# Start of a three-layer transformer kernel on eight cores: one transfer for the own tile, the identity and the norm weights, other transfers moved, values before queries and keys, more filler

## The chip, the cores and the metric

One Trainium2 chip, eight cores, one program on all of them. The time of a run is the device time of the slowest core, in microseconds (us). Engines: TensorE (PE for its matmuls, PEld for its weight loads), VectorE (DVE), ScalarE (ACT), GpSimd (POOL), SyncE (SP). SP and ACT also issue transfers (DMAs) from queues of their own. A time such as "8.86 us" is counted from the start of that core's span.

## The reference

`x` is 4 x 256 x 256 (batch, tokens, D = 256), fp32.

```
x = x + 0.5 * ffn(layernorm(x))        # stage 0
x = x + gated_linear(layernorm(x))     # stage 1
x = x + 0.5 * ffn(layernorm(x))        # stage 2, the same weights

ffn(x): h = rmsnorm(x, ln1_w)
        q, k, v = h @ wq, h @ wk, h @ wv             # 16 heads of 128
        x = x + softmax(causal(q k' / sqrt(128))) v @ wo
        h = rmsnorm(x, ln2_w)
        x + top-6-of-16 experts(h) + shared expert(h)
gated_linear(x): elu + 1 features, running sums over tokens, @ W_out
```

## The kernel before

Each core owns one 128-token tile of one batch row (`OWN` = 1) and computes tile 0, the "past" tile, beside it, since attention needs its keys and values. Layer norm and rms norm are merged into one scale (`both_norms`), found on DVE by seven steps (`rsqrt`) on single columns. Every fp32 operand is split into a rounded high part and a rest (names ending in `h` and `l`), and a product runs as three passes, low x high, high x high, high x low. ACT (L500) or POOL (L441, for the pieces in `POOL_ROUNDS`) makes the high part of a weight piece, POOL always makes the rest (L446).

Weights arrive in 104 pieces in the order of the list `ORDER`, all issued by SP (L427) into a staging buffer, mostly 128 rows of 2 KB. The first four are the roots of the attention: `qk 0` (queries and keys of head 0), `wv 0` (values of heads 0 and 1), `qk 1`, `qk 2`. POOL rounds and splits pieces 0 and 1, ACT rounds pieces 2 and 3 (`START, POOL_START = 4, 2`), each in the order of its own program, which is fixed: an engine that waits holds back all that stands behind it.

The start of the program, around the change:

* SP issues tile 0 (`X`, L416), then the pieces. ACT issues the own tile (L502), the identity and the norm weights `lnw` (both L504, both counted on one semaphore `ld_first`), the mask and the sums matrix (L506, `ld_const`), and then waits for `ld_first` before its first instruction (L508).
* DVE waits for both tiles, takes their statistics (L986, L989), the seven steps for both (L387 to L402), and the two shifts (L993).
* ACT makes both centred tiles `Z` (L619), PE turns them with the identity (`transpose_z`, L1132, four 128 x 128 blocks), ACT rounds the turned blocks times `lnw` to `hT` high (`hT_high`, L489), DVE makes `hT` low (`hT_low`, L721).
* PE runs filler matmuls on zeros (`keep_warm`, L1118, 128 x 512): 15 ahead of the transposes, 5 behind them. Then `project_qk(0)` (12 matmuls of 256 columns, L1078), which waits for the four `hT` high blocks, `project_v(0, 0)` (6), `project_qk(1)` (12), and `scores(0)` (L1179, six matmuls), the first attention scores.
* DVE's masked minimum of the scores (L758) needs the mask; the sums matrix is used only in stage 1, and POOL rounds it (L468) behind the first four pieces.

The lines that set the fillers and the order:

```
pe.wait_ge(zeroed, 1)
keep_warm(15, bank[0])
pe.wait_ge(ld_first, 16 * 2)
transpose_z(0, 0)
transpose_z(0, 1)
keep_warm(5, bank[0])
```

## Time and profile before

| | |
|---|---|
| median of 3 runs | 267.9 us (267.44 to 268.9) |
| the profiled execution's own time | 267.91 us |
| its span, slowest core (core 6) | 266.1 us |
| spans of the eight cores | 263.2 to 266.1 us |
| PE busy, core 6 | 253.3 us, 95% of the span |
| DVE, ACT, POOL busy | 74%, 59%, 64% |
| DMA | 32.29 MB, mean 121 GB/s |
| chain that ended last | PE 60%, DVE 24%, ACT 7%, DMA 3%, issue 2%, POOL 2% |

The own time of the execution is 1.8 us longer than the longest span: it holds what lies around the program. The granted clock is a share of TensorE's full clock of 2.4 GHz; 0.50 is 1.2 GHz. Rows of a timeline merge equal neighbours ("x15"), and the duration is from the first start to the last end.

### The profile page before, as it was taken

Reading aid. Unit: us, or ns where it says so; the run is one execution under the profiler, and the core shown is the slowest. Engines: PE = TensorE matmul, PEld = TensorE weight load, DVE = VectorE, ACT = ScalarE, POOL = GpSimd, SP = SyncE. Lnnn points to the kernel's source line nnn. Section 1 sums busy time; section 2 is a strip of 40 time slices with the busy share of each in tenths; the row PEclk is TensorE's granted clock in tenths of the full one; section 3 lists DMA queues with packets and bytes.
Section 4 is the critical chain, followed back from the end, with each engine's and each line's share of the span. In section 5 each row is a group of like instructions: output and inputs, shape, how many; then the busy total and the mean of one; then the engine's idle time right before and its main releaser. Section 6 shows DMA issues by size and latency. Waiting matters only on the chain.

```text
span 266.1 us, 5565 instructions; the slowest of 8 cores (263.2 to 266.1 us)
## 1 busy us (share of the span) xinstructions
PE 253.3 (95%) x1843; PEld 231.6 (87%) x1847; DVE 197.8 (74%) x704; ACT 157.9 (59%) x405; POOL 171.1 (64%) x142
## 2 busy tenths in 40 slices
PE   8699999999998989999999998989999999999995
PEld 2397999999997679999999984588999999599995
DVE  4558888787877599555488988668888888578553
ACT  1549868787855467665547724136677776265551
POOL 1637899999965079999415825021999996067550
PEclk9799999999999999999999999999999999999999
DMA  5954558676454136686522330000455435223000
GB/s 129 299 160 134 151 150 227 174 190 175 117 159 127 67 118 154 184 226 171 177 81 80 120 121 0 2 11 28 120 159 160 118 121 154 87 60 118 2 0 20
DMA packets 16011, 32.29 MB, mean 121 GB/s; under 512 B 1904, under 2 KB 2672, under 8 KB 15984
## 3 DMA queue, kind: packets, MB, share of 16 engines
q1 hardware_dynamic: 15264, 31.41, 41.0%
q10 hardware_dynamic: 720, 0.53, 0.7%
q8 instruction: 15, 0.25, 0.4%
q14 instruction: 12, 0.10, 0.1%
HBM read 31.80 MB, written 0.13 MB: 120 GB/s over the span
## 4 chain that ended last, share of the span: by engine, by line
PE 60%; DVE 24%; ACT 7%; DMA 3%; issue 2%; POOL 2%; ACTq 0%; DVEq 0%
PE bank L1078 40%; PE bank L1223 5%; ACT bank L530 4%; PE bank L1179 4%; DVE QK L740 3%; PE bank L1286 3%; DVE work L775 3%; DMA lnw<-ln_dram 3%; PE bank L1118 2%; PE bank L1190 2%; DVE bank L758 2%; DVE Vl L729 2%; DVE Cl L793 2%; PE bank L1095 2%; DVE work L856 2%
## 5 line engine op out<-in xcount | busy, mean ns | idle before, releaser
L446 POOL TENSOR_TENSOR ring_l<-raw,ring_h 128x512 fp32r<-128x512 f32 (+1 forms) x82 | 115.3, 1421 | 56.3 <-ACT ring_h L500 54.8
L500 ACT ACTIVATE ring_h<-raw 128x512 fp32r<-128x512 f32 (+1 forms) x67 | 45.2, 693 | 0.0
L1078 PE MATMUL bank<-ring_h,hT 128*128 128x256 f32 (+1 forms) x200 | 35.9, 301 | 0.0
L530 ACT ACTIVATE bank<-bank,nmax 128x256 f32<-128x256 f32 (+1 forms) x48 | 19.7, 410 | 25.7 <-DVE nmax L758 25.7
L849 DVE SCALAR_TENSOR_TENSOR work<-work,bank 128x192 f32<-128x192 f32 (+2 forms) x54 | 15.7, 332 | 20.3 <-ACT work L585 20.2
L446 POOL TENSOR_TENSOR kept_l<-raw,kept_h 128x768 fp32r<-128x768 f32 (+3 forms) x18 | 29.8, 1663 | 0.7
L1078 PEld LDWEIGHTS bank<-ring_h,hT 128*128 128x128 f32 x200 | 30.2, 189 | 0.0
L1078 PE MATMUL bank<-hT,ring_h 128*128 128x256 f32 x192 | 28.7, 286 | 0.0
L1078 PE MATMUL bank<-kept_h,hT 128*128 128x384 f32 (+3 forms) x144 | 28.2, 317 | 0.0
L1118 PE MATMUL bank<-zeros 128*128 128x512 bf16 x81 | 24.8, 436 | 1.4 <-DVE zeros L982 1.2
L1078 PEld LDWEIGHTS bank<-hT,ring_h 128*128 128x128 f32 x192 | 25.8, 195 | 0.0
L1179 PE MATMUL bank<-QK 128*128 128x128 f32 (+1 forms) x144 | 24.9, 298 | 0.2 <-DVE QK L748 0.2
L1078 PEld LDWEIGHTS bank<-kept_h,hT 128*128 128x128 f32 x144 | 23.5, 188 | 0.0
L740 DVE TENSOR_TENSOR QK<-bank,QK 128x512 fp32r<-128x512 f32 (+2 forms) x48 | 20.7, 460 | 3.3 <-ACT QK L521 3.3
L1078 PE MATMUL bank<-ring_l,hT 128*128 128x256 f32 (+1 forms) x100 | 22.3, 304 | 0.9 <-DVE Vl L729 0.9
L592 ACT ACTIVATE PT<-bank 128x384 fp32r<-128x384 f32 (+1 forms) x27 | 12.6, 466 | 16.9 <-PE bank L1286 16.8
L585 ACT ACTIVATE work<-bank,half_rstd 128x384 f32<-128x384 f32 (+2 forms) x27 | 14.8, 553 | 12.5 <-PE bank L1078 11.4
L441 POOL TENSOR_SCALAR ring_h<-raw 128x512 fp32r<-128x512 f32 x15 | 9.4, 626 | 17.4 <-PE bank L1078 11.2
L775 DVE TENSOR_SCALAR work<-bank,rinv 128x256 f32<-128x256 f32 (+1 forms) x48 | 19.6, 436 | 1.1
L521 ACT ACTIVATE QK<-bank 128x512 fp32r<-128x512 f32 (+1 forms) x32 | 17.4, 544 | 5.1 <-PE bank L1078 5.0
L1078 PE MATMUL bank<-hT,ring_l 128*128 128x256 f32 x96 | 19.9, 288 | 0.0
L758 DVE CUSTOM_DVE_ANT_0 bank<-bank,mask 128x256 f32<-128x256 f32 (+1 forms) x48 | 17.7, 396 | 2.7 <-PE bank L1179 2.6
(161 smaller groups left out, 614.6 us busy)
## 6 DMA issues: line engine op xcount, KB each, us to landing
raw<-att_dram SPq DMA_DIRECT2D x68, 256.0 KB, 3.1
raw<-gu_dram SPq DMA_DIRECT2D x18, 384.0 KB, 3.4
raw<-dn_dram SPq DMA_DIRECT2D x10, 384.0 KB, 3.3
raw<-gu_dram SPq DMA_DIRECT2D x4, 256.0 KB, 3.0
raw<-dn_dram SPq DMA_DIRECT2D x2, 256.0 KB, 3.5
raw<-gu_dram SPq DMA_DIRECT2D x1, 368.0 KB, 3.8
raw<-gu_dram SPq DMA_DIRECT2D x1, 352.0 KB, 6.0
mask<-mask_dram ACTq DMA_DIRECT2D x1, 192.0 KB, 7.7
```

The source lines that it names most:

```text
L446: nc.gpsimd.tensor_tensor(lo, raw_place(n), hi.bitcast(F32), ALU.subtract)\
L500: nc.scalar.activation(place(piece)[0], raw_place(n), ACT.Copy).then_inc(act_rounded, 1)
L521: nc.scalar.activation(QKh[:, 512 * (g % 2):512 * (g % 2) + qkn], qk_bank(g)[:, 0:qkn], ACT.Copy).then_inc(qk_hi, 1)
L530: last = nc.scalar.activation(score_bank(g)[:, a:b], score_bank(g)[:, a:b], ACT.Exp, bias=nmax[:, q:q + 1], scale=-1.0, accum_out=rsum[:, ...
L585: nc.scalar.activation(tanh_t[u % 2][:, 0:width(u)], gate_bank(u), ACT.Tanh, scale=half_rstd[:, t:t + 1])\
L740: return v.tensor_tensor(QKl[:, a + o:a + o + n], qk_bank(g)[:, o:o + n], QKh[:, a + o:a + o + n].bitcast(F32), ALU.subtract)
L758: return v.tensor_tensor_reduce(out=score_bank(g)[:, a:b], in0=score_bank(g)[:, a:b], in1=added[:, a:b], scale=-SCALE, scalar=3.0e38, op0= ...
L775: last = v.tensor_scalar(probs[g % 2][:, a:b], score_bank(g)[:, a:b], rinv[:, q:q + 1], None, ALU.mult)
L849: made = [wrote(v.scalar_tensor_tensor(tanh_t[u % 2][:, o], tanh_t[u % 2][:, o], 1.0, gate_bank(u)[:, o], ALU.add, ALU.mult)) for o in halves]
L1078: last = nc.tensor.matmul(o, a, b, start=start and n == 0, stop=stop and n == len(hi + lo) - 1, skip_group_check=not (start and stop))
L1118: nc.tensor.matmul(idle[:, :], zeros[:, 0:P], zeros[:, :], start=True, stop=True)
L1179: last = nc.tensor.matmul(score_bank(g)[:, a:a + keys], part(qk, P * m, P)[q], part(qk, qn, keys)[k], start=n == 0, stop=q == 1, skip_grou ...
```

## The change

Own tile, identity and norm weights become one tensor of 388 columns (`front_dram`, 128 rows of 1552 bytes), landed in one tile `front` by one transfer from ACT's queue. The mask goes to SP's queue behind the fifth weight piece, the sums matrix there behind the sixteenth, and POOL rounds the sums ahead of piece 32. `wv 0` comes first of the pieces, then `qk 0`; the high parts of the first four are made in turn by POOL, ACT, POOL, ACT. ACT's first instruction no longer reads `lnw`. Tile 0 is centred by DVE, the own tile by ACT. PE has 23 fillers ahead of the transposes and 2 behind, and takes the values of head pair 0 ahead of `project_qk(0)`. Three of the seven steps for the residual's norm come ahead of `hT_low`, four behind.

```diff
-    steps = [[("qk", 0), ("wv", 0)]]
+    steps = [[("wv", 0), ("qk", 0)]]
...
-                where = ("start", 0, int(n >= POOL_START)) if n < START else at[piece]
+                where = ("start", 0, n) if n < START else at[piece]
...
-POOL_ROUNDS = (set(SCHEDULE["start", 0, 0]) | {p for p in ORDER if p[:2] == ("moe", 0) and p[2] in FIRST_GROUPS}
+POOL_ROUNDS = (set(SCHEDULE["start", 0, 0] + SCHEDULE["start", 0, 2])
+               | {p for p in ORDER if p[:2] == ("moe", 0) and p[2] in FIRST_GROUPS}
...
-        def zT_bank(k, t): return bank[4 if t else (6 if k == 3 else 5)][:, 0:D]
+        def zT_bank(k, t): return bank[4 if t else (6 if k in (0, 3) else 5)][:, 0:D]
...
 @block.sync
-            sp.dma_start(cols(X, 0), x_in[:, 0, :]).then_inc(ld_x[0], 16)
+            sp.dma_start(cols(X, 0), x_in).then_inc(ld_past, 16)
             for n, piece in enumerate(ORDER):
+                if n == MASK_AT:
+                    sp.dma_start(mask[:, :], mask_in).then_inc(ld_mask, 16)
+                if n == SUMS_AT:
+                    sp.dma_start(sums_raw, sums_in).then_inc(ld_sums, 16)
...
 @block.gpsimd
             for n in range(START):
                 split(n)
-            pool.wait_ge(ld_const, 16 * 2)
-            nc.gpsimd.tensor_scalar(sums[:, :], sums_raw, 1.0, 1.0, ALU.mult, ALU.mult).then_inc(sums_ready, 1)
...
             for n in range(START, past_at):
+                if n == SUMS_ROUNDED_AT:
+                    pool.wait_ge(ld_sums, 16)
+                    nc.gpsimd.tensor_scalar(sums[:, :], sums_raw, 1.0, 1.0, ALU.mult, ALU.mult).then_inc(sums_ready, 1)
...
 @block.scalar
-            act.dma_start(cols(X, 1), x_in[:, 1, :]).then_inc(ld_x[1], 16)
-            for dst, src in ((ident, ident_in), (lnw, ln_in)):
-                act.dma_start(dst[:, :], src).then_inc(ld_first, 16)
-            for dst, src in ((mask, mask_in), (sums_raw, sums_in)):
-                act.dma_start(dst[:, :], src).then_inc(ld_const, 16)
-            act.wait_ge(ld_first, 16 * 2)
-            nc.scalar.activation(ss[:, 0:1], lnw[:, 0:1], ACT.Exp)
+            act.dma_start(front[:, D:], front_in).then_inc(ld_front, 16)
+            act.wait_ge(zeroed, 1)
+            nc.scalar.activation(ss[:, 0:1], zeros[:, 0:1], ACT.Exp)
...
-                qk_high(0)
                 if L == 0:
                     v_high(L, 0, 0)
+                qk_high(0)
...
+            act.wait_ge(ld_front, 16)
+            round_weights("start", 0, 1)
+            act.wait_ge(shift_ready, 1)
+            nc.scalar.activation(cols(Z, OWN), cols(X, OWN), ACT.Identity, scale=scales[:, OWN:OWN + 1],
+                                 bias=shift[:, OWN:OWN + 1]).then_inc(z_own_ready, 1)
             for t in range(TILES):
-                act.wait_ge(centre_ready, t + 1)
-                nc.scalar.activation(cols(Z, t), cols(X, t), ACT.Identity, scale=scales[:, t:t + 1],
-                                     bias=shift[:, t:t + 1]).then_inc(z_ready, 1)
-            hT_high(0, 0)
-            hT_high(0, 1)
-            round_weights("start", 0, 1)
+                hT_high(0, t)
+            round_weights("start", 0, 3)
...
 @block.vector
-            for t in range(TILES):
-                v.tensor_scalar(shift[:, t:t + 1], mv3[:, t, 0:1], scales[:, t:t + 1], -1.0, ALU.mult, ALU.mult)\
-                    .then_inc(centre_ready, 1)
-            dve.wait_ge(ld_first, 16 * 2)
+            v.tensor_scalar(shift[:, OWN:OWN + 1], mv3[:, OWN, 0:1], scales[:, OWN:OWN + 1], -1.0, ALU.mult, ALU.mult)\
+                .then_inc(shift_ready, 1)
+            centred(Z, 0, scales[:, 0:1]).then_inc(z_ready, 1)
+            rsqrt(*(layer_norm(t) for t in range(TILES)), steps=range(3))
             hT_low(0, 0)
             hT_low(0, 1)
-            rsqrt(*(layer_norm(t) for t in range(TILES)))
-            dve.wait_ge(ld_const, 16 * 2)
+            rsqrt(*(layer_norm(t) for t in range(TILES)), steps=range(3, 7))
...
 @block.tensor
+                if L == 0:
+                    project_v(L, 0, 0, wait_hT_high(0, 0))
                 project_qk(0)
-                if L == 0:
-                    project_v(L, 0, 0)
...
-            keep_warm(15, bank[0])
-            pe.wait_ge(ld_first, 16 * 2)
+            keep_warm(23, bank[0])
+            pe.wait_ge(ld_front, 16)
             transpose_z(0, 0)
             transpose_z(0, 1)
-            keep_warm(5, bank[0])
+            keep_warm(2, bank[0])
```

PE's first rows, from the fillers to the first scores, before (the "x8" of `hT,ring_h` are matmuls of `project_qk`, `ring_h,hT` those of `project_v`; a row names the moving tile ahead of the one that is loaded):

```order
L1118 MATMUL bank<-zeros 128x512 x15
L1132 MATMUL bank<-ident,Z 128x128 x4
L1118 MATMUL bank<-zeros 128x512 x5
L1078 MATMUL bank<-hT,ring_l 128x256 x2
L1078 MATMUL bank<-hT,ring_h 128x256 x8
L1078 MATMUL bank<-hT,ring_l 128x256 x2
L1078 MATMUL bank<-ring_l,hT 128x256 x2
L1078 MATMUL bank<-ring_h,hT 128x256 x4
L1078 MATMUL bank<-hT,ring_l 128x256 x2
L1078 MATMUL bank<-hT,ring_h 128x256 x8
L1078 MATMUL bank<-hT,ring_l 128x256 x2
L1179 MATMUL bank<-QK 128x128
```

And of the change:

```order
L1126 MATMUL bank<-zeros 128x512 x23
L1142 MATMUL bank<-front,Z 128x128 x4
L1126 MATMUL bank<-zeros 128x512 x2
L1086 MATMUL bank<-ring_l,hT 128x256 x2
L1086 MATMUL bank<-ring_h,hT 128x256 x4
L1086 MATMUL bank<-hT,ring_l 128x256 x2
L1086 MATMUL bank<-hT,ring_h 128x256 x8
L1086 MATMUL bank<-hT,ring_l 128x256 x4
L1086 MATMUL bank<-hT,ring_h 128x256 x8
L1086 MATMUL bank<-hT,ring_l 128x256 x2
L1189 MATMUL bank<-QK 128x128
```

The six matmuls of the values stand ahead of the 24 of heads 0 and 1, eight fillers more ahead of the transposes, three fewer behind.

ACT's first rows, before:

```order
L502 DMA X<-x_dram 128x256
L504 DMA ident<-ident_dram 128x128
L504 DMA lnw<-ln_dram 128x4
L506 DMA mask<-mask_dram 128x384
L506 DMA work<-sums_dram 128x256
L508 ACT_TABLE_LOAD
L508 ACTIVATE ss<-lnw 128x1
L619 ACTIVATE Z<-X,shift,scales 128x256 x2
L489 ACTIVATE hT<-bank,lnw 128x128 x4
L500 ACTIVATE ring_h<-raw 128x512 x2
```

And of the change:

```order
L512 DMA front<-front_dram 128x388
L514 ACT_TABLE_LOAD
L514 ACTIVATE ss<-zeros 128x1
L510 ACTIVATE ring_h<-raw 128x512
L626 ACTIVATE Z<-front,shift,scales 128x256
L499 ACTIVATE hT<-bank,front 128x128 x4
L510 ACTIVATE ring_h<-raw 128x512
```

One rounding of a weight piece (the `qk 0` piece) now stands ahead of the own tile's `Z`, and one `Z` is gone from ACT.

## Rows read from the trace of the kernel before

**Rows 1.** All cores: span and mean granted clock.

```profile
core 0: 263.2 us, clock 1.000
...
core 6: 266.1 us, clock 0.994
```

**Rows 2.** Chain that ended last, in order of time: start us, us, what.

```profile
1.63 7.10 DMA lnw<-ln_dram
```

**Rows 3.** Timeline of core 6, 0 to 20 us: start us, us, engine, line, operation.

```profile
1.17 6.30 PE L1118 MATMUL bank<-zeros 128*128 128x512 bf16 x15 [1.17 <-DVE zeros L982]
...
4.21 0.76 DVE L986 BATCH_NORM_STATS2 stats<-X 128x6 f32<-128x256 f32 x2 [3.04 <-DMA X<-x_dram]
...
7.26 0.33 DVE L993 TENSOR_SCALAR shift<-mv,scales 128x1 f32<-128x1 f32 x2
8.59 0.62 POOL L441 TENSOR_SCALAR ring_h<-raw 128x512 fp32r<-128x512 f32 x1 [0.89 <-DMA raw<-att_dram]
...
8.86 1.08 ACT L619 ACTIVATE Z<-X,shift,scales 128x256 f32<-128x256 f32 x2
9.30 1.27 POOL L446 TENSOR_TENSOR ring_l<-raw,ring_h 128x512 fp32r<-128x512 f32 x1
...
9.59 0.84 PE L1132 MATMUL bank<-ident,Z 128*128 128x128 f32 x4 [2.11 <-ACT Z L619]
...
10.03 1.14 ACT L489 ACTIVATE hT<-bank,lnw 128x128 fp32r<-128x128 f32 x4
...
16.53 0.86 PE L1179 MATMUL bank<-QK 128*128 128x128 f32 x6
```

**Rows 4.** Stretches of core 6, PE alone: busy, granted clock, DMA share, GB/s.

```profile
8.00:10.00 2.00, 0.41 (x3) 1.00 1.10 306
10.00:12.00 2.00, 2.00 (x8) 0.62 0.97 329
12.00:14.00 2.00, 2.00 (x10) 0.53 1.01 274
```

**Rows 5.** Timeline of core 0, 0 to 20 us.

```profile
1.18 4.71 PE L1118 MATMUL bank<-zeros 128*128 128x512 bf16 x15 [1.18 <-DVE zeros L982]
...
8.17 0.84 PE L1132 MATMUL bank<-ident,Z 128*128 128x128 f32 x4 [2.29 <-ACT Z L619]
...
8.62 1.14 ACT L489 ACTIVATE hT<-bank,lnw 128x128 fp32r<-128x128 f32 x4
8.85 1.24 PE L1118 MATMUL bank<-zeros 128*128 128x512 bf16 x5
...
9.36 1.13 DVE L721 SCALAR_TENSOR_TENSOR hT<-bank,lnw,hT 128x128 fp32r<-128x128 f32 x4 [2.31 <-ACT hT L489]
9.63 0.65 ACT L500 ACTIVATE ring_h<-raw 128x512 fp32r<-128x512 f32 x1
...
12.32 0.40 PE L1078 MATMUL bank<-hT,ring_l 128*128 128x256 f32 x2
...
13.76 0.86 PE L1179 MATMUL bank<-QK 128*128 128x128 f32 x6
```

**Rows 6.** Who PE waited for on core 0, 14 to 95 us: total, times, longest us (all rows).

```profile
PE bank L1190 <- DVE work L775: 0.9, 2, 0.5
PE bank L1286 <- DVE work L856: 0.5, 1, 0.5
PE bank L1078 <- DVE PT L783: 0.3, 1, 0.3
```

**Rows 7.** DMA issues of core 6, 0 to 3 us: KB each, us from issue to landing.

```profile
mask<-mask_dram ACTq DMA_DIRECT2D x1, 192.0 KB, 7.7
...
ident<-ident_dram ACTq DMA_DIRECT2D x1, 64.0 KB, 4.8
lnw<-ln_dram ACTq DMA_DIRECT2D x1, 2.0 KB, 7.1
```

**Rows 8.** The same of core 6 for the first weight piece alone (issued at 1.14).

```profile
raw<-att_dram SPq DMA_DIRECT2D x1, 256.0 KB, 4.5
```

More of the change, by code:

```diff
@@ L90 @@
 FFN_NORMS = (1, 4)
-PAST_NORM = 3, 0
-Z_AT = {kt: n for n, kt in enumerate(kt for kt in NORMS if kt[0] not in FFN_NORMS and kt != PAST_NORM)}
+FIRST_OWN, PAST_NORM = (0, OWN), (3, 0)
+Z_AT = {kt: n for n, kt in enumerate(kt for kt in NORMS if kt[0] not in FFN_NORMS and kt not in (FIRST_OWN, PAST_NORM))}
 EARLY_V = 1, 1
@@ L114 @@
 EARLY_STEPS = (1, 3, 4, 6, 7, 9, 10, 12, 14)
-START, POOL_START = 4, 2
+START = 4
+MASK_AT, SUMS_AT, SUMS_ROUNDED_AT = 5, 16, 32
 def moe_pieces(L, names):
@@ L175, with program @@
 STAGED_AT, FREED_BY = staging_places()
-def program(nc, x_in, att_in, gu_in, dn_in, ln_in, ident_in, mask_in, sums_in, out):
+def program(nc, x_in, front_in, att_in, gu_in, dn_in, mask_in, sums_in, out):
     ctx = ExitStack()
@@ L185, in sem @@
             return ctx.enter_context(nc.semaphore(name))
-        X, Y, Z = (sb(n, TILES * D) for n in "XYZ")
+        front = sb("front", TILES * D + P + 2 * DC)
+        X = front[:, 0:TILES * D]
+        ident = front[:, TILES * D:TILES * D + P]
+        lnw = front[:, TILES * D + P:TILES * D + P + 2 * DC]
+        Y, Z = (sb(n, TILES * D) for n in "YZ")
         def hl(name, cols):
@@ L214, in program @@
         g_terms = [(GKh, GKl), (PTh, PTl)]
-        ident, mask = sb("ident", P), sb("mask", 384)
+        mask = sb("mask", 384)
         sums_raw, sums = work[:, 3072:3072 + 2 * P], sb("sums", 2 * P, F32R)
-        lnw = sb("lnw", 2 * DC)
         stats, mv = sb("stats", TILES * 6), sb("mv", TILES * 2)
@@ L292, in landed @@
             eng.wait_ge(ld_raw[n % LANDINGS], 16 * (n // LANDINGS + 1))
-        ld_x, ld_first, ld_const = [sem(f"ld_x{t}") for t in range(TILES)], sem("ld_first"), sem("ld_const")
+        ld_past, ld_front, ld_mask, ld_sums = sem("ld_past"), sem("ld_front"), sem("ld_mask"), sem("ld_sums")
         ld_raw = [sem(f"ld_raw{s}") for s in range(LANDINGS)]
@@ L302, in program @@
         zeroed = sem("zeroed")
[L303 removed]
+        shift_ready, z_own_ready = sem("shift_ready"), sem("z_own_ready")
         past_stats, pool_step, z_past_ready = sem("past_stats"), sem("pool_step"), sem("z_past_ready")
@@ L793, in context_low @@
                     v.tensor_tensor(own, bank[6][:, qn:qn + P], own.bitcast(F32), ALU.add).then_inc(ctx_ready, 1)
-                qk_low(0)
                 if L == 0:
                     v_low(L, 0, 0)
+                qk_low(0)
                 qk_low(1)
+                if L == 0:
+                    dve.wait_ge(ld_mask, 16)
                 masked_scores(0)
@@ L983, in _ @@
             v.memset(prob[:, :], 2.0)
-            for t in range(TILES):
-                dve.wait_ge(ld_x[t], 16)
+            for t, loaded in enumerate((ld_past, ld_front)):
+                dve.wait_ge(loaded, 16)
                 last = v.bn_stats(stats3[:, t, :], cols(X, t))
@@ L991, in _ @@
             rsqrt(*(both_norms(t) for t in range(TILES)))
-            for t in range(TILES):
-                v.tensor_scalar(shift[:, t:t + 1], mv3[:, t, 0:1], scales[:, t:t + 1], -1.0, ALU.mult, ALU.mult)\
-                    .then_inc(centre_ready, 1)
-            dve.wait_ge(ld_first, 16 * 2)
+            v.tensor_scalar(shift[:, OWN:OWN + 1], mv3[:, OWN, 0:1], scales[:, OWN:OWN + 1], -1.0, ALU.mult, ALU.mult)\
+                .then_inc(shift_ready, 1)
+            centred(Z, 0, scales[:, 0:1]).then_inc(z_ready, 1)
+            rsqrt(*(layer_norm(t) for t in range(TILES)), steps=range(3))
             hT_low(0, 0)
             hT_low(0, 1)
-            rsqrt(*(layer_norm(t) for t in range(TILES)))
-            dve.wait_ge(ld_const, 16 * 2)
+            rsqrt(*(layer_norm(t) for t in range(TILES)), steps=range(3, 7))
             for L in range(2):
@@ L1126, in transpose_z @@
                     source = Z
-                    if (k, t) == PAST_NORM:
+                    if (k, t) == FIRST_OWN:
+                        pe.wait_ge(z_own_ready, 1)
+                    elif (k, t) == PAST_NORM:
                         pe.wait_ge(z_past_ready, 1)
@@ L1464 @@
         "att": att, "gu": gu, "dn": dn,
-        "ln": np.concatenate([a["ln1_w"].reshape(DC, P).T, a["ln2_w"].reshape(DC, P).T], 1),
-        "ident": np.eye(P, dtype=np.float32),
-    }
+    }
+    ln = np.concatenate([a["ln1_w"].reshape(DC, P).T, a["ln2_w"].reshape(DC, P).T], 1)
+    beside_own = np.concatenate([np.eye(P, dtype=np.float32), ln], 1)
     x = a["x"].reshape(NB, TILES, P, D)
@@ L1474 @@
         past = np.full((P, P), 0.0 if half else -1e30, np.float32)
-        own = {"x": np.stack([x[b, 0], x[b, half]], 1),
+        own = {"x": x[b, 0], "front": np.concatenate([x[b, half], beside_own], 1),
                "mask": np.concatenate([causal, past, causal], 1), "sums": sums}
@@ L1479 @@
     nc = bacc.Bacc("TRN2", target_bir_lowering=False, num_devices=CORES)
-    names = ("x", "att", "gu", "dn", "ln", "ident", "mask", "sums")
+    names = ("x", "front", "att", "gu", "dn", "mask", "sums")
     args = [nc.dram_tensor(n + "_dram", maps[0][n + "_dram"].shape, F32, kind="ExternalInput").ap()
```

2 lines of the change are left out of this document (1 added, 1 removed).

## The prediction

> **What bounds the kernel now.** First the spans of the cores: they differ by 2.9 us, and the slowest shows the lower mean clock [rows 1]. Then the first scores on the fastest and on the slowest core: 13.76 and 16.53 us [rows 3, 5]. From there to the end both take the same: 263.2 - 13.76 = 249.4 and 266.1 - 16.53 = 249.6 us. So the time is the start of the first scores on the slowest core, plus 249.6, plus the 1.8 us around the program. The change touches almost nothing behind that point, and the sum is about those first 16.5 us.
>
> The chain of waits says what sets them: a transfer of 2 KB, the norm weights, for 7.10 us [rows 2]. DVE has the shifts at 7.59; ACT's centring starts at 8.86, when `lnw` has landed (1.63 + 7.1 = 8.73) [rows 3, 7]. It is late though it is small: piece 0, issued at 1.14, landed after 4.5 us, at 5.64, and the identity (1.15 + 4.8) at 5.95; the rounding of piece 1 started at 8.59 after a wait on its transfer, and `lnw` landed at 8.73 [rows 3, 7, 8]. Each transfer of ACT's queue lands beside the one of SP's queue that has its place in the row, although 64 KB stand beside 256 and 2 KB beside 256. Both have 128 rows; the two queues seem to move row by row in turn. That reading, not the bytes, is what I use for `front`. The Trainium skill ("DMA: Bandwidth & Descriptors", Queues, rings and completion order) has each engine take turns between its queues by whole packets, usually of many descriptors; by that rule the identity would have landed well ahead of piece 0, and `front` would land no later than tile 0, which would take the first half of rival 1 away. The rows decide, and they show equal rows, not large packets.
>
> Second, the clock. PE's fillers end at 7.47 on core 6, the transposes start at 9.59, and PE is busy for 0.41 of the 2 us from 8 to 10; the granted clock is 0.62 from 10 to 12 and 0.53 from 12 to 14, so 1.2 GHz for most of it [rows 3, 4]. From transposes to scores core 6 takes 16.53 - 9.59 = 6.94 us, core 0 at full clock 13.76 - 8.17 = 5.59 [rows 3, 5]: the low clock costs 1.35 us.
>
> **The change part by part**, for core 6.
>
> *One transfer.* `front` stands beside tile 0, which landed at 4.2 [rows 3]. It has 70 KB more than the own tile alone; at piece 0's rate (256 KB from 4.2 to 5.64, 178 GB/s) that is 0.4 us, so it lands at 4.6. At worst it lands with the first piece, as the identity did: 5.9. From the start of both statistics to the shift are 7.26 - 4.21 = 3.05 us, of which one statistic (0.38) now lies ahead of `front`: shift at 4.6 + 2.7 = 7.3. DVE then centres tile 0; no row shows this on DVE, and I take 0.5 for it with its shift (ACT's takes 0.54), bounds 0.3 and 0.7. Transposes could start at 7.3 + 0.5 + 0.2 = 8.0 instead of 9.59.
>
> *Two things hold that back.* ACT now rounds piece 1 (`qk 0`) ahead of the own tile's `Z`. Piece 1 landed at 8.55 [rows 3]. The bytes ahead of it are the same as before (128 + 199 + 512 KB against 128 + 128 + 64 + 2 + 512); the 128 small rows of `lnw` are gone. What they cost no row shows: between nothing and the 1.7 us that piece 1 was slower than piece 0 (8.55 - 5.64 = 2.9 against 1.2 for its bytes at 213 GB/s). I take 0.25, near the lower end, since the mask's rows no longer follow either but the bytes are the same: 8.3. The rounding takes 0.65 [rows 5], `Z` 0.54: own `Z` at 9.5, and ACT is free for `hT` high at H = 9.6.
>
> The other is the filler. At full clock five take 1.24 us from first start to last end, 0.216 from start to start (the last is 0.38 long) [rows 5]. Eight more make 1.7 us: 7.47 + 1.7 = 9.2, transposes at 9.2, and `hT` high 0.44 later (10.03 - 9.59): H = 9.64. So both give H = 9.6, where before it was 10.03: **-0.4 us**. The filler that stops the fall of the clock also uses up most of the earlier landing.
>
> *The clock.* Between 9.2 and the first product PE is idle for well under 1 us, after 8 us of work; the clock stays: **-1.35 us**. On core 0 PE was idle for 2.3 us ahead of the transposes and its mean clock was still 1.000 [rows 1, 5], so a gap of that size can go either way, and one under 1 us is clear of both.
>
> *Order on PE.* Before, the first product started after four `hT` high blocks, H + 1.19, and the scores at H + 5.14 (8.62 to 13.76) [rows 5]. Now the values need two: start at H + 0.65. Four matmuls run; DVE's first two low blocks end at H + 1.3 (9.36 + 0.57 - 8.62); the last two matmuls end at H + 1.6. Then `qk 0` and `qk 1`, 12 each, at 1.44 us for 12 (12.32 to 13.76 [rows 5]), with their low blocks ready at H + 1.9: scores at H + 4.5, **-0.65 us**. The two fillers (0.43 us) end before H + 0.65.
>
> *POOL.* Its first pieces: `qk 0` low after ACT's rounding, 1.27 us, then 0.62 and 1.27 for `qk 1` [rows 3]: from piece 1's landing 0.65 + 0.1 + 1.27 + 0.7 + 1.3 = 4.0 us, at 12.3. PE wants `qk 1` at H + 3.0 = 12.6. Covered with 0.3 us to spare; without that spare PE waits one for one.
>
> *Mask and sums.* The mask landed at 9.8 (2.11 + 7.7) [rows 7]. Behind five pieces it has 1280 + 192 + 327 KB ahead of or in it; 1800 KB were moved by 10 us (2 us each at 0, 187, 187, 213, 306 GB/s), and piece 1 was 1.7 us behind such a count, so it lands at about 12. DVE wants it 1.4 us after the scores start, at 15.5. Nothing, with 3 us of cover. POOL's 0.4 us for the sums moves to where no PE wait is on POOL [rows 6]: nothing. The split of the seven steps puts 0.8 us on DVE while it waits for ACT: nothing.
>
> **Sum**: -0.4 - 1.35 - 0.65 = -2.4 us. Scores at 14.1, span 263.7, and 267.91 - 2.4 = **265.5 us**. The execution's own 267.91 is the median of the runs, so no correction. The other cores stay below: for core 0 the same terms give scores near 13.
>
> **The rivals.**
> 1. *`front` or the first pieces land late.* `front` at 5.9 gives the shift at 8.6, H = 9.7, little changed; piece 1 as before at 8.55 or up to 0.3 later gives H = 9.9 to 10.2, and if POOL's spare is gone too, scores at 14.7: 266.1 us. For it: eight cores load at once and landings differ by core. Against: the bytes ahead are fewer. Chance 0.14.
> 2. *The clock falls all the same* on at least one core: +1.35 us, 266.9 us. For it: it fell on core 6 after a like start, and three fillers behind the transposes are gone. Against: the long gap is gone. 0.12.
> 3. *Slower: the fillers run at the low clock to the end.* On core 6 all 15 took 6.30 us, 0.42 each [rows 3], against 4.71 on core 0. If 23 do, they end at 1.17 + 9.8 = 11.0, and the transposes queue behind them: H = 11.4; 30 matmuls at up to twice 0.12 add 3 at most, 2.7 taken; scores at 18.6, 270.0 us. It begins to cost when fillers end after 9.2, and is slower than before once they end later than about 11 with half-clock products behind. Against: the stretch from 8 to 10 us shows the clock granted in full on this core [rows 4], so it rose by the end of 15. The Trainium skill ("TensorE: Matmul & The Clock Gate", Part 1) says that the point at which the clock rises differs between runs of one kernel; by that rule core 6's start is not the latest there can be, and the chance is not nothing. 0.04, with 0.02 for a late mask or weights that come to bind behind the scores.
> 4. *The saving does not reach the end*: a core that runs ahead of its weights waits for them later. PE waited for no POOL or DMA from 14 to 95 us even on core 0, which was 2.8 us ahead of core 6 [rows 6], and core 6 only comes to where core 0 was. 0.06, 266.5 to 267.5.
> The forecast has 0.62.
>
> **How the numbers follow.** What a measurement here can tell from no change is about 0.5%, 1.3 us: faster means below 266.6. Forecast and rival 1 are faster, and some of rival 4: 0.77. Same: rival 2 and most of rival 4, 0.17. Slower: 0.06. Range: downwards, if piece 1 lands 1 us earlier and the fillers end sooner (the clock rises earlier in some starts), H = 8.7: 264.6. Upwards to rival 2: 266.9.
>
> **What would show it.** Right: `front` lands near 4.6 and beside tile 0; ACT's rounding of `qk 0` waits on a transfer until about 8.3; no stretch from 8 to 14 us below full clock on any core; scores at 13 to 14.1 on all cores, spans within 1 us of each other, and 249.6 us behind the scores. Wrong: a clock of 0.50 after 10 us; a PE wait on POOL for `ring_l`; DVE waiting on the mask; or more than 250 us behind the scores.

## The result, and the profile after

| | before | the change |
|---|---|---|
| median | 268.5 us (17 runs) | 267.6 us (17 runs, 265.4 to 292.2) |
| ratio of the comparison | | 0.9931 [0.9904, 0.9959] |
| the same on another chip | 268.3 us (10 runs) | 265.9 us (6 runs), 0.9913 [0.9889, 0.9937] |
| profiled execution, own time | 267.91 us | 265.44 us |
| its spans | 263.2 to 266.1 us | 263.1 to 263.6 us |

The change is faster by 0.7% on one chip and 0.9% on the other. The profiled execution is 2.47 us shorter than that of before, where 2.4 was forecast; it is also the shortest of the 17. In some executions of either kernel, mostly on two or four cores, the mean clock is 0.98; in the profiles that have it (e2, e4) the granted clock is 0.81 from about 237 us to the end, long after the stretch this study is about. Ratios and counts leave out the executions in which one half of the chip took over 1% longer than the other or the whole over 1.5% longer than the kernel's fastest, three of the change above 282 us among them. Both lie behind the 267.6 (the eight of the change with neither have a median of 265.7), and the first behind e4's median, so I judge each kernel by the start of its cores too. Core 0 of e4 has 252.2 us behind its first scores instead of 249.5:

```profile
230.00:235.00 5.00, 5.00 (x31) 1.00 0.11 8
245.00:250.00 5.00, 5.00 (x39) 0.81 0.01 3
```

The cores after, span and mean granted clock, answer to [rows 1]; core 6 now stands with the rest:

```profile
core 0: 263.4 us, clock 1.000
...
core 3: 263.6 us, clock 0.999
...
core 6: 263.3 us, clock 1.000
```

Timeline of core 3, the slowest, 0 to 20 us, to be read against [rows 3]:

```profile
1.18 8.07 PE L1126 MATMUL bank<-zeros 128*128 128x512 bf16 x23 [1.18 <-DVE zeros L991]
...
3.74 0.75 DVE L995 BATCH_NORM_STATS2 stats<-front 128x6 f32<-128x256 f32 x2 [2.58 <-DMA front<-x_dram]
...
6.27 0.15 PEld L1126 LDWEIGHTS bank<-zeros 128*128 128x128 bf16 x1 [0.27 <-issue]
...
6.70 0.15 PEld L1126 LDWEIGHTS bank<-zeros 128*128 128x128 bf16 x1 [0.28 <-issue]
6.79 0.21 DVE L1001 TENSOR_SCALAR shift<-mv,scales 128x1 f32<-128x1 f32 x1
6.92 0.53 DVE L714 TENSOR_SCALAR Z<-front,mv,scales 128x256 f32<-128x256 f32 x1
7.12 1.62 PEld L1126 LDWEIGHTS bank<-zeros 128*128 128x128 bf16 x8 [0.28 <-issue]
7.13 0.63 ACT L510 ACTIVATE ring_h<-raw 128x512 fp32r<-128x512 f32 x1 [4.48 <-DMA raw<-att_dram]
...
7.67 0.59 ACT L626 ACTIVATE Z<-front,shift,scales 128x256 f32<-128x256 f32 x1
...
9.08 0.60 PE L1142 MATMUL bank<-front,Z 128*128 128x128 f32 x4
...
9.50 1.14 ACT L499 ACTIVATE hT<-bank,front 128x128 fp32r<-128x128 f32 x4 [1.24 <-PE bank L1142]
9.52 0.59 PE L1126 MATMUL bank<-zeros 128*128 128x512 bf16 x2
...
10.18 0.50 PE L1086 MATMUL bank<-ring_l,hT 128*128 128x256 f32 x2
...
14.12 0.86 PE L1189 MATMUL bank<-QK 128*128 128x128 f32 x6
```

The reader is to see three things. Both centred tiles are there at 7.45 and 8.26, but the transposes start only when the 23 fillers let them, and the transposes' row has no idle time in brackets: they queued. `hT` high starts at H = 9.50, the scores at 14.12. And 263.6 - 14.12 = 249.5 us lie behind the scores, against 249.6 before.

The stretches of core 3, PE alone, where [rows 4] had 0.62 and 0.53:

```profile
8.00:10.00 2.00, 2.00 (x12) 1.00 1.02 290
10.00:12.00 2.00, 1.93 (x14) 1.00 1.07 321
12.00:14.00 2.00, 2.00 (x19) 1.00 1.06 265
```

The transfers of core 3 issued up to 1.2 us (KB each, us from issue to landing), where [rows 7, 8] had 4.8, 7.1 and 4.5; all three are issued within 0.45 us:

```profile
raw<-att_dram SPq DMA_DIRECT2D x1, 256.0 KB, 4.1
front<-front_dram ACTq DMA_DIRECT2D x1, 194.0 KB, 3.2
front<-x_dram SPq DMA_DIRECT2D x1, 128.0 KB, 3.0
```

The chain of waits begins with PE's own fillers, and no transfer is in it. In order of time (start us, us, what), against [rows 2]:

```profile
1.18 8.07 PE bank L1126 x23
...
10.18 4.12 PE bank L1086 x30
```

### The profile page after: what moved, and what is told of

It reads as the page before. It is cut to its first block, busy times and chain, and to the rows that moved or that the text cites. A ratio compares the mean times of both kernels' runs of the same rounds, so it can differ in the third digit from the quotient of the medians.

```text
span 263.6 us, 5579 instructions; the slowest of 8 cores (263.1 to 263.6 us)
## 1 busy us (share of the span) xinstructions
PE 253.2 (96%) x1852; PEld 231.2 (88%) x1852; DVE 198.2 (75%) x704; ACT 157.3 (60%) x404; POOL 170.8 (65%) x142
## 4 chain that ended last, share of the span: by engine, by line
PE 63%; DVE 24%; ACT 7%; issue 3%; POOL 2%; DVEq 0%; ACTq 0%
PE bank L1086 40%; PE bank L1126 5%; PE bank L1233 5%; ACT bank L536 4%; PE bank L1189 4%; PE bank L1296 3%; DVE QK L747 3%; DVE work L782 3%; DVE bank L765 2%; PE bank L1200 2%; DVE Vl L736 2%; DVE Cl L800 2%; PE bank L1103 2%; DVE work L865 2%; DVE Cl L797 1%
## 5 line engine op out<-in xcount | busy, mean ns | idle before, releaser
L1086 PE MATMUL bank<-hT,ring_h 128*128 128x256 f32 x192 | 28.1, 282 | 0.0
L1126 PE MATMUL bank<-zeros 128*128 128x512 bf16 x90 | 25.8, 420 | 1.2 <-DVE zeros L991 1.2
L1086 PEld LDWEIGHTS bank<-hT,ring_h 128*128 128x128 f32 x192 | 25.1, 190 | 0.0
L450 POOL TENSOR_SCALAR ring_h<-raw 128x512 fp32r<-128x512 f32 x15 | 9.3, 623 | 18.8 <-PE bank L1086 13.9
L1189 PEld LDWEIGHTS bank<-QK 128*128 128x128 f32 x144 | 19.1, 190 | 0.6 <-DVE QK L755 0.4
```

The lines of the kernel that those rows point to most:

```text
L1086: last = nc.tensor.matmul(o, a, b, start=start and n == 0, stop=stop and n == len(hi + lo) - 1, skip_group_check=not (start and stop))
L1126: nc.tensor.matmul(idle[:, :], zeros[:, 0:P], zeros[:, :], start=True, stop=True)
L1189: last = nc.tensor.matmul(score_bank(g)[:, a:a + keys], part(qk, P * m, P)[q], part(qk, qn, keys)[k], start=n == 0, stop=q == 1, skip_grou ...
```

## The experiments

The theory T: the time is the first scores' start on the slowest core plus 249.6; the low clock costs 1.35 us where it comes, the order of heads and values on PE is worth about 0.6, and the filler gives back most of the earlier landing. The main rival: the transfer, not the filler, brings the gain, since it also shortens PE's gap. The edits are one part alone on the kernel before (e1, e5), one part undone or resized (e2 to e4, e8, e9), the tile 0 centring made in other ways (e6, e7, e10, e11), and the change itself once more (e12). A **fall** below is a core whose mean clock is about 0.994 (as core 6 of [rows 1]), in a few cases 0.987. Where such a core was profiled, its clock had gone to 1.2 GHz at its start; for the others the mean clock alone says so.

The table holds, for each profiled execution, the start of the transposes as a mean of eight cores, the first scores on the slowest core, and how many executions of the kernel had a fall. The profile is one execution of each kernel: the change and e12 are the same kernel, and their mean differs by 0.22 us.

| kernel | transposes, mean | scores, slowest | with a fall | ratio to before |
|---|---|---|---|---|
| before | 8.75 | 16.53 | 68 of 72 | |
| the change | 8.64 | 14.12 | 0 of 14 | 0.9931 [0.9904, 0.9959] |
| e1, before with 23 fillers | 8.73 | 14.69 | 2 of 12 | 0.9966 [0.994, 0.9993] |
| e5, before with one transfer | 8.28 | 15.77 | 9 of 12 | 0.9946 [0.9924, 0.9968] |
| e2, change, 15 fillers | 7.79 | 13.44 | 7 of 12 | 0.996 [0.994, 0.9981] |
| e3, change, 19 fillers | 8.46 | 14.31 | 1 of 9 | 0.9939 [0.9914, 0.9965] |
| e4, change, heads first | 8.40 | 14.51 | 2 of 11 | 1.0 [0.9978, 1.0023] |
| e8, mask on ACT's queue | 8.53 | 16.37 | 8 of 11 | 0.9943 [0.9921, 0.9965] |
| e12, the change again | 8.86 | 16.00 | 2 of 6 | 0.9913 [0.9889, 0.9937] |

**e1: eight more fillers, nothing else.**

```diff
-            keep_warm(15, bank[0])
+            keep_warm(23, bank[0])
```

> The kernel before with 23 fillers ahead of the transposes instead of 15, nothing else. My theory (three terms: clock 1.35 us, earlier turning 0.4, order of the products 0.65): only the clock term comes, so no core's granted clock falls between 8 and 14 us, from transposes to first scores every core takes 5.6 us, the slowest core starts its scores at 14.6 to 15.2 us instead of 16.53, slowest span 264.2 to 264.8, ratio 0.993 to 0.996. Rival (the fillers are the whole gain): ratio as the change, slowest span 263.6 or less. Rival (fillers do nothing, the clock falls as before): ratio 1.00 and a core with a clock of 0.50 for 2 us.

Measured: 266.03 us in the profiled execution, median 266.5. No fall in the profile, and scores at 14.69 on the slowest core. They come at H + 5.13 to H + 5.14, as on the cores of the kernel before that keep the clock. Between the two profiled executions this line alone takes 1.9 of the 2.47 us; over all executions it brings about half, for its ratio is 0.9966 (I had expected 0.993 to 0.996) and that of the change 0.9931. Falls remain in 2 of 12 executions. In its first 20 us, core 3 still waits for `lnw`:

```profile
8.28 0.20 ACT L508 ACTIVATE ss<-lnw 128x1 f32<-128x1 f32 x1 [3.92 <-DMA lnw<-ln_dram]
...
9.12 0.84 PE L1132 MATMUL bank<-ident,Z 128*128 128x128 f32 x4 [1.16 <-ACT Z L619]
```

PE was idle for 1.16 us ahead of the transposes here and kept its clock; with 2.11 us on core 6 of before it did not [rows 3, 4].

**e5: the transfer alone.** Own tile, identity and norm weights in one transfer; the mask and the sums stay behind it on ACT's queue, 15 fillers.

```diff
-            act.dma_start(cols(X, 1), x_in[:, 1, :]).then_inc(ld_x[1], 16)
-            for dst, src in ((ident, ident_in), (lnw, ln_in)):
-                act.dma_start(dst[:, :], src).then_inc(ld_first, 16)
+            act.dma_start(front[:, D:], front_in).then_inc(ld_x[1], 16)
...
-            act.wait_ge(ld_first, 16 * 2)
+            act.wait_ge(ld_x[1], 16)
```

> The kernel before with the own tile, the identity and the norm weights in one transfer and nothing else (mask and sums behind it on the same queue, 15 and 5 fillers, queries and keys first). Theory (small rows of 128 packets each land with the weight piece that has their place in the other queue): the one transfer lands within 0.5 us of tile 0, at 4 to 5 us; ACT's centring starts right behind the shifts at 6.7 to 8.0 us instead of 7.4 to 8.9; first high block at 7.9 to 9.2, scores 5.14 us later, 13.0 to 14.3 on cores whose clock stays. The gap ahead of the transposes shrinks, so fewer cores than 1.5 in 8 fall below full clock, about one start in 15 as with the change with 15 fillers: ratio 0.993 to 0.998. Rival (bytes decide the landing): the transfer lands with the first weight piece at 5.5 to 6.5, nothing gained: ratio 0.998 to 1.002.

Measured: `front` lands with tile 0, and the transposes start 0.47 us earlier in the mean (8.28 for 8.75). The scores are at 13.48 to 14.22 on the six cores that keep the clock, and at 15.72 and 15.77 on the two that lose it. Of 96 core starts 12 have a fall, where I had put one in 15; before it was one in three. In executions these make 9 of 12. The main rival is half right: by the ratio the transfer alone brings 0.5% and e1's filler alone 0.3%, with intervals that overlap. So either part alone is worth about half of what the change brings (0.7 and 0.9%), and the transfer does its share partly through fewer falls. What is out is that it does without the filler. Core 1 is one of the two. Its timeline:

```profile
8.49 1.10 ACT L620 ACTIVATE Z<-front,shift,scales 128x256 f32<-128x256 f32 x2 [2.77 <-DVE shift L994]
...
9.23 1.09 PE L1133 MATMUL bank<-front,Z 128*128 128x128 f32 x4 [2.70 <-ACT Z L620]
```

The fillers end at 6.54, ACT's centring waits for the shift and PE for the centring, 2.70 us idle. The transposes already run at the low clock (1.09 us, where others take 0.84). Its stretches, PE alone:

```profile
8.00:10.00 2.00, 0.77 (x4) 0.64 0.94 311
10.00:12.00 2.00, 2.00 (x8) 0.50 1.03 323
```

The transfer lets the work start earlier; by itself it does not guard the clock, since from the end of 15 fillers to the shift on DVE and the centring on ACT PE has nothing.

**e2 and e3: 15 and 19 fillers in the changed kernel.**

```diff
-            keep_warm(23, bank[0])
+            keep_warm(15, bank[0])
```

> The changed kernel with 15 fillers again ahead of the transposes, nothing else. My theory: transposes of the cores whose fillers ended late (9.1 us) come forward to 7.5 to 8.6 us, so a core whose clock stays starts its scores at 12.7 to 13.6; PE then idles for 1.0 to 2.5 us between fillers and transposes, and with the four transposes and two fillers behind it the clock falls on one to three of the eight cores, which then start their scores at 14 to 15: slowest span 264 to 264.8, ratio to before 0.993 to 0.997. Rival (the long filler is not needed, because the earlier transposes close the gap): no core falls, slowest span 263.3 or less, ratio below the change's.

> The changed kernel with 19 fillers ahead of the transposes. My theory (on half of the cores, the slowest among them, the transposes start when the last filler ends): fillers end 0.86 us earlier, the idle gap stays under 1.5 us, the clock stays, the slowest core starts its scores at 13.6 to 13.9 instead of 14.12, slowest span 263.1 to 263.4: 0.0 to 0.4 us faster than the change, ratio 0.990 to 0.993. Rival (the fillers are on no path, weights or the norm set the start): the same as the change within 0.1 us. Rival (the clock needs them): one core or more at 1.2 GHz for 2 us, slowest span over 264.

Measured, 15: the transposes start at 7.79 in the mean, 0.85 us earlier than in the change, and the profile has no fall and scores at 12.64 to 13.44. But 7 of 12 executions have one, and the median is 266.7. So the eight fillers delay the mean core by about 0.8 us and save 1.35 us, or more, in half of the executions. On the slowest core, which alone sets the time, the delay is smaller: 0.68 us between the two profiles, and the three executions with 15 fillers that have neither a fall nor the late low clock, at 265.63 to 265.98, are no faster than the change's eight. The mean core's gain from the transfer is there in the profile of 15 fillers, and the 23 hand it back.

Measured, 19: 1 fall in 9, but nothing gained on the slowest core (14.31 against 14.12). That is a miss. Core 4's timeline says why:

```profile
6.45 2.49 POOL L455 TENSOR_TENSOR ring_l<-raw,ring_h 128x512 fp32r<-128x512 f32 x2
...
8.00 1.09 DVE L714 TENSOR_SCALAR Z<-front,mv,scales 128x256 f32<-128x256 f32 x1
...
9.24 0.63 PE L1142 MATMUL bank<-front,Z 128*128 128x128 f32 x4 [1.22 <-DVE Z L714]
```

Four fillers fewer, and PE waits 1.22 us for tile 0's centring instead. On core 3 of the change that instruction took 0.53 us, here 1.09: it ends at 9.09, 0.15 us behind POOL's splitting, the second of the x2 in the first row, which ends at 8.94.

**e6: the centring in another form.** DVE's instruction also sums its output into an accumulator; with 19 fillers. In this form tile 0's values come out wrong, as far as is known because the shift is left out of them, so only its times are of use.

```diff
-            centred(Z, 0, scales[:, 0:1]).then_inc(z_ready, 1)
+            link(v.tensor_scalar(shift[:, 0:1], mv3[:, 0, 0:1], scales[:, 0:1], -1.0, ALU.mult, ALU.mult))
+            v.tensor_scalar(cols(Z, 0), cols(X, 0), scales[:, 0:1], shift[:, 0:1], ALU.mult, ALU.add,
+                            accum_out=sm[:, 0:1]).then_inc(z_ready, 1)
```

> The change with 19 fillers, and DVE centres tile 0 as scale times x plus shift with its accumulator written too (into a scratch column, used by nothing), behind one shift more. Theory (DVE's plain tensor-scalar on 256 columns waits until POOL's running instruction has ended, which made it 1.1 us instead of 0.4 on half of the cores): this form doesn't wait for POOL; it takes 0.35 to 0.6 us on every core, also while POOL runs; first high block 3.9 to 4.1 us behind the statistics' start or at the end of the fillers; slowest core starts its scores at 13.4 to 13.9 instead of 14.31 with 19 fillers; ratio 0.989 to 0.993. Rival (the 1.1 us are not from POOL, or this form waits as well): 1.0 us or more on some core, slowest scores over 14.1.

Measured: the centring takes 0.54 us on all eight cores, and 0.08 more to read the accumulator, also where POOL's splitting has begun ahead of it, as on core 6:

```profile
8.37 1.27 POOL L455 TENSOR_TENSOR ring_l<-raw,ring_h 128x512 fp32r<-128x512 f32 x1 [0.73 <-ACT ring_h L510]
8.49 0.54 DVE L1004 TENSOR_SCALAR_CACHE_REDUCE Z<-front,scales,shift 128x256 f32<-128x256 f32 x1
...
9.18 0.63 PE L1144 MATMUL bank<-front,Z 128*128 128x128 f32 x4 [2.25 <-DVE Z L1004]
```

In the change the same work took 0.40 or 0.41 us on the five cores where POOL was done before it began, and 0.53, 1.24 and 1.02 us on the three where POOL was not: each time it ended 0.14 to 0.16 us behind POOL (core 3: 6.92 + 0.53 = 7.45, POOL's end 7.30). Here the two run side by side. The Trainium skill ("SBUF — State Buffer", Who interferes with whom) says that `tensor_scalar` can enter a mode that takes the port pair DVE shares with GpSimd, for a whole instruction, and that the form which also writes out its accumulator does not; by that rule 1.09 against 0.54 is what e3 and e6 should show, and they agree. The median is 265.4, the ratio 0.9889 [0.9865, 0.9912], the lowest of the study but not clear of the change's, with no fall in 6. Yet the slowest core's scores came at 14.24 where I had 13.4 to 13.9: tile 0 landed late there (first statistic at 5.07, on core 3 of the change at 3.74). The wait for POOL, and its absence in this form, are shown; that it was what held the slowest core is not.

**e7: ACT centres both tiles**, behind its rounding of piece 1, with 19 fillers.

```diff
-            centred(Z, 0, scales[:, 0:1]).then_inc(z_ready, 1)
...
+            for t, made in enumerate((z_ready, z_own_ready)):
+                act.wait_ge(shift_ready, t + 1)
+                nc.scalar.activation(cols(Z, t), cols(X, t), ACT.Identity, scale=scales[:, t:t + 1],
+                                     bias=shift[:, t:t + 1]).then_inc(made, 1)
```

> The change with 19 fillers and both centred tiles made by ACT again, tile 0 first, behind its rounding of piece 1. Theory: ACT never waits for POOL; tile 0 is ready 0.6 us after the later of shift and rounding: first high block 4.3 to 4.5 us after the statistics' start, 1.3 us after the rounding's end, against 1.4 to 1.9 after the shift where DVE waited for POOL. The slowest core starts its scores at 13.6 to 14.1. On cores where DVE did not wait it is 0.3 to 0.5 us later than with DVE. Ratio 0.990 to 0.994, between 19 fillers with DVE and the accumulator form. Rival (DVE's wait is hidden by fillers and piece 1): the same as 19 fillers with DVE.

Measured: median 266.2, ratio 0.9925 [0.9896, 0.9955]. The transposes start at 9.02 in the mean, later than in any other kernel, and 2 of 6 executions have a fall (scores at 15.99 and 15.61 on two cores of the profiled one, where I had 13.6 to 14.1 for the slowest). Behind a rounding that waits for piece 1, two centrings are one too many.

**e4: heads ahead of values**, as before, in the changed kernel.

```diff
-                if L == 0:
-                    project_v(L, 0, 0, wait_hT_high(0, 0))
                 project_qk(0)
+                if L == 0:
+                    project_v(L, 0, 0)
```

> The changed kernel with the order of the roots undone: piece qk 0 first and wv 0 second, the products, the high and the low parts of head 0 ahead of the values. My theory: the first product waits for all four high blocks again, first scores 5.1 us after the first high block instead of 4.6, 0.4 to 0.65 us later on every core; slowest span 264.0 to 264.3, ratio 0.992 to 0.995. Rival (the order is hidden, since the two orders hold the same 30 matmuls and the low blocks decide): the same as the change within 0.1 us.

Measured: from H to the scores 5.13 to 5.16 us on the cores, where the change has 4.60 to 4.63. The order is worth 0.53 us. The ratio of 1.0 says nothing on this: 7 of its 11 counted executions show the low clock at the end, two others have a fall, and the two with every core at full clock to the end are at 265.8 and 266.0.

**e8: mask and sums back behind `front` on ACT's queue.**

```diff
-                if n == MASK_AT:
-                    sp.dma_start(mask[:, :], mask_in).then_inc(ld_mask, 16)
-                if n == SUMS_AT:
-                    sp.dma_start(sums_raw, sums_in).then_inc(ld_sums, 16)
...
+            act.dma_start(mask[:, :], mask_in).then_inc(ld_mask, 16)
+            act.dma_start(sums_raw, sums_in).then_inc(ld_sums, 16)
```

> The changed kernel with mask and sums issued from ACT's queue behind the front transfer, as before, instead of between SP's weight pieces. Theory (the queues move row by row in turn, so the mask stands beside piece 0 and the sums beside piece 1): pieces 0 and 1 land 0.3 to 1.0 us later than in the change (ACT's rounding of piece 1 starts at 7.2 to 8.6 instead of 6.5 to 8.1), the first high block follows on the cores where ACT's rounding is last; slowest scores 14.1 to 14.7; ratio 0.993 to 0.996. Rival (the place of the mask costs nothing, since the fillers hold the start): slowest scores within 0.1 us of the change's 14.12, same ratio.

Measured: it costs more than the prediction had priced, which was nothing. The transfers of core 3 issued up to 1.2 us:

```profile
raw<-att_dram SPq DMA_DIRECT2D x1, 256.0 KB, 8.4
front<-front_dram ACTq DMA_DIRECT2D x1, 194.0 KB, 3.6
mask<-mask_dram ACTq DMA_DIRECT2D x1, 192.0 KB, 8.6
```

Piece 0 takes 8.4 us for the change's 4.1, and lands beside the mask. Core 3 is the extreme: over the eight cores piece 0 takes 4.9 to 8.4 us, in the change 3.4 to 5.1, and on each of them the mask lands 0.1 to 0.5 us behind it. With three transfers merged into one, the mask has moved up the queue to stand beside the first piece. So piece 1 is late too, and ACT's rounding of it, with the own tile's centring behind it, starts at 10.75 on this core (7.13 on core 3 of the change):

```profile
10.75 0.63 ACT L506 ACTIVATE ring_h<-raw 128x512 fp32r<-128x512 f32 x1 [7.13 <-DMA raw<-att_dram]
```

Scores at 16.37 there, where I had 14.1 to 14.7, and at full clock: this loss is the landing alone. The 23 fillers do not guard against the late piece either, since they end before it: 8 of 11 executions have a fall, and the ratio is 0.9943. On core 1 PE had only 0.36 us of idle time ahead of tile 0's transposes, then 1.80 us ahead of the own tile's, and its clock fell at about 10.6:

```profile
7.96 0.41 PE L1140 MATMUL bank<-front,Z 128*128 128x128 f32 x2 [0.36 <-DVE Z L712]
10.18 0.44 PE L1140 MATMUL bank<-front,Z 128*128 128x128 f32 x2 [1.80 <-ACT Z L624]
```

**e9 to e11: who rounds which of the first pieces.** e9 has POOL round pieces 0 and 1 as before and ACT 2 and 3, with 23 fillers. e10 has this, ACT centring both tiles and 19 fillers; e11 the same with 21.

```diff
-POOL_ROUNDS = (set(SCHEDULE["start", 0, 0] + SCHEDULE["start", 0, 2])
+POOL_ROUNDS = (set(SCHEDULE["start", 0, 0] + SCHEDULE["start", 0, 1])
...
-            round_weights("start", 0, 1)
...
+            round_weights("start", 0, 2)
```

> The changed kernel with the high parts of pieces 0 and 1 made by POOL and of 2 and 3 by ACT, as before (23 fillers, values first). Theory (ACT's rounding of piece 1 ahead of the own tile's centring holds the first high block back only where piece 1 lands late): ACT centres the own tile right behind the shift, and POOL, busy longer, makes DVE wait for it on more cores when it centres tile 0 (1.0 us and more); the last filler holds the others. First high block at 8.9 to 9.7, POOL's rest of piece 2 at the time PE wants it or up to 0.3 us later; slowest scores 14.0 to 14.5, ratio 0.991 to 0.995, the same as the change within 0.2 us. Rival (the interleaving is needed: POOL with both pieces is late with queries and keys 0): PE waits over 0.5 us for POOL ahead of the scores on most cores, slowest scores over 14.6, ratio over 0.995.

> As the run before, but 19 fillers and both centred tiles made by ACT, which now rounds nothing ahead of them. Theory: first high block 1.3 us behind the shift or at the filler's end, 8.2 to 9.4 us, no wait of DVE for POOL on the way; POOL's rest of piece 2 is ready about 3.1 us behind the first high block, where PE wants it at 3.0; scores 4.6 to 4.8 us behind the first high block, slowest core 13.6 to 14.0, ratio 0.989 to 0.993, at most one core start in 80 below full clock. Rival (POOL becomes the bound): scores over 5 us behind the first high block on most cores, ratio 0.993 or more.

> The run before with 21 fillers. Theory: the last filler ends 0.43 us later, which moves only cores on which it ends after 8.2 us: slowest scores 13.7 to 14.2; fewer falls of the clock, none in 12 runs: ratio 0.989 to 0.993, within 0.1 us of 19 fillers in the runs in which no clock falls. Rival: the fillers decide on every core, 0.4 us later than with 19.

Measured: medians of 265.48, 265.47 and 265.43, ratios 0.991 [0.9886, 0.9934], 0.9918 [0.9889, 0.9948] and 0.9906 [0.9885, 0.9928], scores on the slowest core at 14.07, 14.19 and 14.17, falls in 0, 1 and 0 of 6 executions. None can be told from the change, and e10 misses the 13.6 to 14.0 that I had for its scores. Making the high parts in turn buys nothing that a run shows, and neither does centring on DVE once ACT is free of piece 1.

**e12: the change itself**, beside them on the same chip.

> The changed kernel itself, beside the kernel before on one chip, as the variants were timed. Theory (what is left after the clock is saved is a start that ends with the last filler or the norm on every core; rounding by turns and the four extra fillers move it by 0.2 us at most): median 265.4 to 265.8, ratio 0.989 to 0.993, no core below full clock at the start, the same as roots not interleaved (265.48) and as the variants with ACT's centring (265.43, 265.47) within 0.3 us. Rival (the interleaving or 23 fillers cost): 266.0 or more, ratio over 0.9935.

Measured: median 265.9, ratio 0.9913 [0.9889, 0.9937], and 2 of 6 executions with a fall, where I had expected none, the profiled one among them (267.3 us, scores at 16.00 on core 7). Its timeline:

```profile
7.95 1.26 POOL L455 TENSOR_TENSOR ring_l<-raw,ring_h 128x512 fp32r<-128x512 f32 x1 [0.46 <-ACT ring_h L510]
...
8.16 1.21 DVE L714 TENSOR_SCALAR Z<-front,mv,scales 128x256 f32<-128x256 f32 x1
...
9.51 0.63 PE L1142 MATMUL bank<-front,Z 128*128 128x128 f32 x4 [1.63 <-DVE Z L714]
```

And its stretches, PE alone:

```profile
8.00:10.00 2.00, 0.49 (x5) 1.00 0.94 303
10.00:12.00 2.00, 1.94 (x11) 0.80 1.02 320
12.00:14.00 2.00, 2.00 (x11) 0.50 1.04 306
```

POOL starts 0.21 us ahead of DVE, the centring takes 1.21 instead of some 0.4 to 0.5, PE is idle for 1.63 us, and the clock falls from about 11 us on. This is rival 2, and the last wait ahead of it is for the one instruction that the change put on DVE. That the clock would have stayed without DVE's wait for POOL, some 0.8 us of the 1.63, is argued and not shown: tile 0 also landed late there (first statistic at 4.98), and core 6 of e6 kept its clock over 2.25 us.

## Why the prediction came out as it did

*What bounds the kernel.* Held. Before, after and in every profiled kernel without the late low clock, 249.3 to 249.6 us lie behind the first scores of the core that starts them last.

*H, the start of `hT` high.* Forecast 9.6 (-0.4), measured 9.50 (-0.53). Of its two causes one held: the fillers end at 9.25 on the slowest core (forecast 9.2) and the transposes are queued behind them. The other did not bind: piece 1 was put at 8.3 and ACT's rounding of it started at 7.13, on the other cores between 6.65 and 8.12. `front` was put at 4.6, by equal rows; it landed 3.2 us after issue, with tile 0, at about 3.9. The reading of equal rows fits: on all eight cores `front` landed 0.2 to 0.4 us behind tile 0, and before the identity 0.1 to 0.5 us behind piece 0. What the prediction inferred from whole packets, an identity well ahead of piece 0, was too strong: if the 128 rows are spread evenly over 16 engines, each has 8 of them, and turns of that size would also land it beside piece 0. (It also counted `front` as 199 KB where the profile has 194; nothing rests on it.)

*Where the turn's 0.53 came from.* The prediction gave it to the landing. The table says otherwise for the mean of the cores: before and e1, both with the old transfers, have transposes at 8.75 and 8.73 in the mean and the change 8.64, while the change with 15 fillers has 7.79. The transfers and the split centring bring 0.96 us, of which the fillers take back 0.85; these are single executions, and two of the change itself differ by 0.22. The prediction named this trade (transposes possible at 8.0, held to 9.2), but booked what was left to the landing. On the slowest core, e4 against e1 (14.51 for 14.69, same order, both with 23 fillers) leaves some 0.2 us for all else together, one execution each. Most of the -0.53 stands in e1 already (14.69 - 5.14 = 9.55 for H): its slowest core had `lnw` at 8.28, core 6 of before at 8.73. How much of that is chance of the execution stays open.

*The clock, -1.35.* Held in the profiled execution: from transposes to scores 5.04 us, without a stretch below full clock. It is the largest term there, and e1 shows that one number in one line brings it. Over executions it holds less firmly (the prediction gave a fall 0.12): with 23 fillers ahead of the transposes falls still came in 2 of 12 (e1), 2 of 11 (e4) and 2 of 20 (the change and e12).

*The order on PE, -0.65.* Right mechanism, sized too high: 5.14 to 4.62 is -0.52, and e4 gives 0.53. The step counted six matmuls and 24 at their rows' pace from H + 0.65 to H + 4.5; the scores came at H + 4.6.

*DVE's centring of tile 0.* This step failed, in its size and its bounds. The prediction took 0.5 us with its shift and bounds of 0.3 and 0.7 from ACT's instruction, and did not ask who else was running. It is 0.40 where DVE is alone, and up to 1.24 in the change's profile (1.36 in e12) where POOL's splitting has begun ahead of it. On the profiled slowest core it was 0.53 and hid under the fillers, so the sum came out all the same; in e12's execution PE waited for it on the core that lost the clock.

*Mask and sums, nothing.* The cover was there (the mask, issued at 3.55, took 7.6 us, so it was there at about 11.2, and was due at about 15.5). But the move was priced by itself and not together with the merging: merging alone would have put the mask beside piece 0 (e8), so the move is a part of the gain, not a neutral one. The rows for this stood in the prediction's first part.

*POOL and the split seven steps, nothing.* Held: `qk 1` was ready, PE went from its first product to the scores without a break (4.12 us, 30 matmuls, in the chain).

*The rivals.* Rival 1 did not occur in the profiled execution of the change. Rival 2 got 0.12 and occurred in 2 of 20 executions. Rival 3's mechanism was there on the slowest core without its size: core 3 took 8.07 us for 23 fillers, core 4 6.52. PE loaded the fillers' weights every 0.43 us on core 3 until 7.1 and every 0.2 us behind that, though the granted clock of the profile reads 1.00 for it all the time; the late change of pace cost 1.5 us of start, and the transposes ran at full pace. Rival 4: the whole of the saving reached the end.

*The number.* 265.5 was forecast against one profiled execution, and that came out at 265.44. Part of this is luck: H came 0.13 us earlier than its term and the order of the products 0.13 us worse than its own, which cancel, and the profiled execution is the shortest of the 17. The median of all 17 is 267.6 and that of e12 265.9. The prediction took the median of three runs of before for the whole spread and had no term for the low clock of the last 25 us or more. What triggers that was not settled.

## What to carry to other kernels

On eight cores the time is that of the worst start: a fall of the clock that came in 194 of 576 core starts sat in 68 of 72 executions, so count it over cores and executions, not in one profile. Filler that guards the clock should end when the real work is ready, neither sooner nor later, and it guards only up to its own end (e8); each earlier landing has to be followed by a cut of the filler, and that cut pays only once the spread of the landing and of whatever waits behind it is small. When several transfers are merged, look at what moves up in their queue, and before an element-wise instruction goes to DVE, look at what POOL does in the same microsecond.

## What the runs showed of the hardware

* A DVE tensor-scalar of 128 x 256 fp32 within SBUF took 0.40 us alone and up to 1.36 when POOL's tensor-tensor had begun ahead of it; with an accumulator written it took 0.54, alone or beside it (e3, e6, e12).
* Transfers of 128 rows in the two queues landed by their place in the queue, whatever their bytes, within 0.5 us of each other in the change and in e8 on all eight cores: 194 KB with 128 KB (3.2 and 3.0 us on core 3), 192 KB with 256 KB (8.6 and 8.4 us on core 3), and in the kernel before 2 KB with 256 KB on core 6 [rows 3, 7]. On one core of e5 it was 0.8 us (4.8 and 4.0).
* The length of PE's idle stretch ahead of the transposes does not alone decide on the clock. In the kernel before it kept the clock at 2.86 and 2.79 us (cores 1 and 3) and lost it at 2.43 and 2.11 (cores 2 and 6); in e5 it kept it at 2.64 and lost it at 2.70 and 2.19. In e12 1.63 us lost it, and in e6 2.25 kept it. Nor is it only the stretch ahead of the first transposes that counts: core 1 of e8 lost the clock with 0.36 us there and 1.80 behind them, while core 3 of e8 kept it with none there and 2.47 behind them.
